# Turning tokens and slots by DMA in fp16 parts, and taking all logits ahead of dispatch

## The chip, the cores and the metric

The kernel runs on one core of a Trainium2 chip. The metric is the device time of one execution in microseconds. The engines are TensorE (PE, with its weight loads as PEld), VectorE (DVE), ScalarE (ACT), GpSimd (POOL) and SyncE (SP), which issues the transfers. They run their own instruction lists and meet at semaphores.

## What is computed

The input is x, 32 batches of 256 tokens with 128 features. Three stages follow each other, each with its residual:

```
x = x + 0.5 * ffn(layernorm(x))      # soft mixture of experts, stage 1
x = x + mixer(layernorm(x))          # state-space scan with a gate, the middle
x = x + 0.5 * ffn(layernorm(x))      # the same mixture again, stage 2

ffn(x):
  xn = rms_norm(x, gamma_x); se = rms_norm(slot_embeds, gamma_slot)   # 8 x 64 = 512 slots
  logits   = xn @ se.T                                                # 256 x 512 per batch
  dispatch = softmax(logits over tokens); slots = dispatch.T @ xn     # 512 x 128
  h = gelu(slots @ w1); processed = h @ w2                            # hidden 512
  combine  = softmax(logits over slots); out = combine @ processed
```

The mixer normalizes, projects to u and z, convolves u along time with a response of 256 steps per feature, gates with silu(z), projects and clips.

## The kernel before

Everything stays in SBUF. A batch is two tiles of 128 tokens (TT = 2), its slots are four tiles (ST = 4), the hidden width four tiles (HT = 4). The batches go through a software pipeline written out by hand: each engine runs `ffn_body` or `body1`/`body2` for step i, and in one step the batches i+3 (normalized tokens), i+2 (logits), i+1 (dispatch into slots), i (hidden and projection) and i-1 (combine and update of x) are worked on side by side. Stage 1 has base 0 and carries the input side of the mixer with it, stage 2 has base NB = 32 and carries the mixer's output side. Between them the convolution runs with large loads of response matrices.

Precision is kept by parts: a value is split into a high part and the rest, and `split3` (L317 to L321) makes three matmuls of the parts. For hidden and logits the parts are f32r.

PE's order within a step of stage 1 is: hidden of batch i (12 wide matmuls), logits of i+2 (6 wide), mixer turn, combine of i-1, logits by slot of i+2 (`logits_by_slot`, L1091, for the column maxima), dispatch of i+1 (24 matmuls, L1118), first projection, `less_colmax` (L1099, which adds the negated column maxima onto the logits in PSUM), second projection, four transposes of the slots (L1219), third projection, two transposes of the tokens (`turn_tokens`, L1184), mixer projection, fourth projection. In stage 2 the turn and the projection of the gated product (`turn_gated`, `project_gated`) stand around and between the hidden matmuls instead of the mixer's work.

The turned slots come out in PSUM; ACT copies the high part (`sTh`, L667) and DVE subtracts to the low part (`sTl`, L969). The turned tokens go the same way (`xTh` L673, `xTl` L984). DVE further takes row maxima (L924), column maxima (L936, then `ncm`, `ncolmax`), the slots' division (L948, L950), normalization (`xn`, L959) and the update of x (L883). `floor_var` (L843) is the floored variance. POOL makes powers (`scale_x`, L521), the parts of the tokens (`xnh`, `xnl`) and of the combine weights (`E_cp`, L542, L544), mixer inputs, the residual, and early in stage 1 the sums of the response.

SP's queue holds the input loads, then for each batch one DMA transpose of the combine weights (`transpose_weights`, L364, 16 blocks of 128x128 fp16), early response loads, in stage 2 the stores. DMAs of one engine are issued in the order of its list.

Of the kernel before, what the change touches and what calls it, by code (L numbers as in the profile page):

```python
# [49 lines left out]
P = 128  # L50
# [6 lines left out]
WIDE = 32768.0  # L57
SHIFT = math.log(HALF)
# [3 lines left out]
def macaron_kernel(nc, x_in, A_log, B_param, C_param, log_dt, in_w, in_b, out_w, out_b,  # L62
# [17 lines left out]
    KP = 384  # L80
    XCH = 8
# [7 lines left out]
    with ctx:  # L89
# [98 lines left out]
        b2 = sb("b2", [P, 1], F32, setup)  # L188
        rb = sb("rb", [P, 1], F32, setup)
# [55 lines left out]
        seT_ps, se_s, w1h_s, w1_s = (sem(n) for n in ("seT_ps", "se_s", "w1h_s", "w1_s"))  # L245
# [10 lines left out]
        xn_s, xT_ps, xTh_s, xT_s = (sem(n) for n in ("xn_s", "xT_ps", "xTh_s", "xT_s"))  # L256
        xnh_s, xnp_s = sem("xnh_s"), sem("xnp_s")
        LT_ps, L_ps = sem("LT_ps"), sem("L_ps")
        cmax_s, ncm_s, ncmax_s, rmax_s, nrmax_s = (sem(n) for n in ("cmax_s", "ncm_s", "ncmax_s", "rmax_s", "nrmax_s"))
# [8 lines left out]
        slots_s = sem("slots_s")  # L268
        sT_ps, sTh_s, sT_s = (sem(n) for n in ("sT_ps", "sTh_s", "sT_s"))
# [28 lines left out]
        def h_bank(k):  # L298
            return (bankA[:, :], bankS[:, 0, :], bankS[:, 1, :], bankP[:, :])[k]

# [57 lines left out]
        def _(sp):  # L358
# [40 lines left out]
            for n in range(NB):  # L399
                transpose_weights(0, n)  # L400
# [17 lines left out]
            for n in range(NB):  # L418
                transpose_weights(NB, n)
                if n > 1:  # L420
                    sp.wait_ge(x_s, NB + n - 1)
                    store(n - 2)
# [6 lines left out]
        def _(pool):  # L429
# [36 lines left out]
            def w1_parts():  # L466

                pool.wait_ge(w_w1, 32)
                link(pool.tensor_tensor(w1g[:, :], raw_w1[:, :], gxcol[:, :].to_broadcast([P, HID]), ALU.mult))
                pool.wait_ge(w1h_s, 1)  # L470
                pool.tensor_tensor(w1l[:, :], w1g[:, :], w1h[:, :].bitcast(F32), ALU.subtract).then_inc(w1_s, 1)
# [52 lines left out]
            def xn_parts(base, i, par, has):  # L524
# [5 lines left out]
                if has(3):  # L530
                    pool.wait_ge(xn_s, i + (base + 4))
                    if has(1):
                        pool.wait_ge(slots_ps, i + (base + 2))
                    pool.tensor_tensor(xnh[:, nxt, :, 0:D], xn[:, :, :],  # L534
                                       zero[:, :].unsqueeze(2).to_broadcast([P, TT, D]), ALU.add).then_inc(xnh_s, 1)
                    pool.wait_ge(xnh_s, i + (base + 4))
                    pool.tensor_tensor(xnl[:, nxt, :, :], xn[:, :, :], xnh[:, nxt, :, 0:D], ALU.subtract)\
                        .then_inc(xnp_s, 1)
# [21 lines left out]
            def body1(i, par, has):  # L560
                ffn_scale(0, i, par, has)
# [6 lines left out]
                if i_is(i, -2):  # L568
                    pool.wait_ge(b2_s, 1)
                    pool.tensor_tensor(rb[:, :], b2[:, :], mhalf[:, 0:1], ALU.pow).then_inc(rb_s, 1)  # L570
                    w1_parts()
# [23 lines left out]
            def body2(i, par, has):  # L595
# [10 lines left out]
                ffn_scale(NB, i, par, has)  # L606
                if has(4):
                    residual(i, has)
                xn_parts(NB, i, par, has)
# [8 lines left out]
        def _(act):  # L618
# [11 lines left out]
            act.activation(w1h[:, :], raw_w1[:, :], ACT.Copy, scale=gxcol[:, 0:1]).then_inc(w1h_s, 1)  # L630
# [14 lines left out]
            def gelu(base, i, tiles):  # L645
                for k in tiles:
                    act.wait_ge(h_ps[k], i + (base + 1))
                    act.activation(hT[:, k, :], h_bank(k), ACT.Gelu).then_inc(gelu_s[k], 1)  # L648

            def combine_weights(base, i, has):  # L650
                act.wait_ge(nrmax_s, i + (base + 3))
                if has(1):
                    act.wait_ge(Ecl_s, i + (base + 2))
                for t in range(TT):
                    act.activation(E_c[:, t, :], bankL[:, t, :], ACT.Exp, bias=nrowmax[:, t:t + 1]).then_inc(Ec_s[t], 1)  # L655

            def exps_and_copies(base, i, has):
                if has(2):
                    if has(1):
                        act.wait_ge(slots_ps, i + (base + 2))  # L660
                    for t in range(TT):
                        act.wait_ge(Ld_ps[t], i + (base + 3))
                        e = act.activation(E_dh[:, t, :], bankL[:, t, :], ACT.Exp)  # L663
                    e.then_inc(Edh_s, 1)
                if has(1):
                    act.wait_ge(sT_ps, i + (base + 2))
                    act.activation(sTh[:, :], bankS[:, 0, :], ACT.Copy).then_inc(sTh_s, 1)  # L667
                if has(2):
                    for t in range(TT):
                        act.activation(bankL[:, t, :], bankL[:, t, :], ACT.Exp).then_inc(Ed_s[t], 1)  # L670
                if has(3):
                    act.wait_ge(xT_ps, i + (base + 4))
                    act.activation(xTh[:, :], bankT[:, base // NB, 0:SEQ], ACT.Copy).then_inc(xTh_s, 1)  # L673
# [6 lines left out]
            def body1(i, par, has):  # L680
                if has(0):
                    gelu(0, i, range(HT))
# [3 lines left out]
                if has(2):  # L686
                    combine_weights(0, i, has)
                exps_and_copies(0, i, has)
# [12 lines left out]
            def body2(i, par, has):  # L701
                if has(3):
                    act.wait_ge(ygT_ps, i + 4)
                    act.activation(mT[:, 0:SEQ], bankT[:, 0, 0:SEQ], ACT.Copy).then_inc(ygT_s, 1)
                if has(0):
                    gelu(NB, i, range(HT))
                if has(2):
                    combine_weights(NB, i, has)
                exps_and_copies(NB, i, has)
# [15 lines left out]
        def _(dve):  # L725
# [8 lines left out]

            for h in range(2):
                dve.memset(xnh[:, h, :, D:D + 1], 1.0)
# [14 lines left out]
            dve.tensor_scalar(ms[:, :], ss[:, :], 1.0 / D, RMS_EPS * RMS_EPS / D, ALU.mult, ALU.max).then_inc(se_floor, 1)  # L751

            def slots_scale():
# [3 lines left out]
                for s in range(ST):  # L757
                    e = dve.tensor_scalar(se_n[:, s, :], se_n[:, s, :], sef[:, s:s + 1], None, ALU.mult)
                e.then_inc(se_row, 1)

            def slots_parts():
# [3 lines left out]
                dve.tensor_tensor(sel[:, :], bankA[:, :], seh[:, :].bitcast(F32), ALU.subtract).then_inc(se_s, 1)  # L765
# [50 lines left out]
            def proc_bound():  # L816
# [3 lines left out]
                link(dve.tensor_tensor(b2[:, :], w2max[:, :], bankS[:, 0, D:D + 1], ALU.mult))  # L820
                dve.tensor_scalar(b2[:, :], b2[:, :], D * 1.01 / (WIDE * WIDE), 1e-30, ALU.mult, ALU.max)\
                   .then_inc(b2_s, 1)

            def w2_scale():

                dve.wait_ge(rb_s, 1)
                dve.wait_ge(w_w2, 16)
                dve.tensor_scalar(w2s[:, :, :], raw_w2[:, :, :], rb[:, 0:1], None, ALU.mult).then_inc(w2_s, 1)
# [57 lines left out]

            def ffn_body(base, i, par, has):
# [397 lines left out]
```

## Time and profile before

| | |
|---|---|
| median of 3 runs | 975.34 us (975.29 to 977.07) |
| profiled execution | 975.31 us |
| its span, first to last instruction | 973.1 us |
| PE / PEld | 906.5 (93%) / 832.9 (86%) us busy |
| DVE / ACT / POOL | 746.6 (77%) / 677.6 (70%) / 526.3 (54%) us busy |
| mean granted clock | 0.971 |

Busy time is a share of the span. Matmuls are pipelined, so the distance from one start to the next is what a matmul costs, and the duration printed is longer. "Idle before" names the engine whose signal ended a wait.

### The profile page before, as it was taken

The page shows a single profiled execution, that of the slowest core. Times are in us where ns is not written, and L with a number is a line of the kernel's source. Part 1 is how long each engine was busy: PE and PEld are TensorE (multiplying, and loading weights), DVE is VectorE, ACT ScalarE, POOL GpSimd, SP SyncE. Part 2 cuts the span into 40 slices and gives each one's busy share as a digit, 9 for nine tenths or more (in the row PEclk, how much of TensorE's full clock was granted, in tenths as well). Part 3 has the DMA queues.
Part 4 walks back from the last instruction along what each step waited for, and adds up shares of the span by engine and source line. Part 5 has one row for each costly group of instructions (what it writes and reads, how often), then busy time and mean ns, then how long its engine had stood idle before and what let it go on. Part 6 is the DMA issues. An engine that isn't in the chain of part 4 may idle for free.

```text
span 973.1 us, 24230 instructions
## 1 busy us (share of the span) xinstructions
PE 906.5 (93%) x8853; PEld 832.9 (86%) x8853; DVE 746.6 (77%) x1981; ACT 677.6 (70%) x1130; POOL 526.3 (54%) x629
## 2 busy tenths in 40 slices
PE   2789999999999999999874699999999999999997
PEld 2679889999999999999774588999999999999987
DVE  4868887877787778776452778888888888888873
ACT  3568877778777777777343467777777777777763
POOL 3667886555655565555303555666555555666530
PEclk9899999999999999999978699999999999999999
DMA  8312213432342112221693122122222221222222
GB/s 197 74 24 44 44 26 72 86 79 57 79 86 43 34 31 43 43 38 27 152 261 88 22 44 50 41 52 54 54 54 51 51 54 41 45 54 54 54 56 39
DMA packets 186955, 60.83 MB, mean 63 GB/s; under 512 B 135457, under 2 KB 186785, under 8 KB 186913
## 3 DMA queue, kind: packets, MB, share of 16 engines
q1 hardware_dynamic: 186480, 60.14, 29.4%
q8 instruction: 27, 0.44, 0.2%
q10 hardware_dynamic: 432, 0.13, 0.1%
q14 instruction: 16, 0.12, 0.0%
HBM read 22.31 MB, written 4.39 MB: 27 GB/s over the span
## 4 chain that ended last, share of the span: by engine, by line
PE 85%; DVE 7%; issue 4%; POOL 2%; ACT 1%; DMA 1%; DVEq 0%; POOLq 0%; ACTq 0%
PE bankP L1128 22%; PE bankS L1118 8%; PE bankA L1019 5%; PE bankL L319 3%; PE bankL L321 3%; PE bankL L320 3%; PE bankT L1091 3%; PE bankS L319 3%; PE bankS L320 3%; PE bankS L321 3%; PE bankL L1099 3%; PE bankS L1219 3%; PE bankA L1022 3%; PE bankT L1174 2%; PE bankA L319 2%
## 5 line engine op out<-in xcount | busy, mean ns | idle before, releaser
L1128 PE MATMUL bankP<-w2s,hT 128*128 128x128 f32 x2048 | 275.5, 278 | 0.0
L1128 PEld LDWEIGHTS bankP<-w2s,hT 128*128 128x128 f32 x2048 | 248.2, 192 | 0.0
L521 POOL TENSOR_TENSOR scale_x<-floor_var,mhalf 128x2 f32<-128x2 f32 x64 | 44.8, 701 | 224.6 <-DVE floor_var L843 224.3
L544 POOL TENSOR_TENSOR E_cp<-E_c,E_cp 128x1024 f16<-128x1024 f32 x64 | 137.1, 2142 | 5.1
L924 DVE TENSOR_REDUCE rowmax<-bankL 128x2 f32<-128x1024 f32 x64 | 78.4, 1225 | 68.4 <-PE bankL L321 68.3
L663 ACT ACTIVATE E_dh<-bankL 128x512 f16<-128x512 f32 x128 | 69.5, 595 | 78.6 <-PE bankL L1099 78.6
L655 ACT ACTIVATE E_c<-bankL,nrowmax 128x512 f32<-128x512 f32 x128 | 80.9, 683 | 38.6 <-DVE nrowmax L926 38.1
L655 ACT ACT_TABLE_LOAD x61 | 78.3, 1283 | 34.5 <-DVE nrowmax L926 33.9
L936 DVE TENSOR_REDUCE colmax<-bankT 128x4 f32<-128x1024 f32 x64 | 78.3, 1224 | 16.2 <-PE bankT L1091 14.6
L978 DVE TENSOR_TENSOR E_dl<-bankL,E_dh 128x512 f16<-128x512 f32 x128 | 82.1, 683 | 2.6 <-ACT bankL L670 1.6
L534 POOL TENSOR_TENSOR xnh<-xn,zero 128x256 f16<-128x256 f32 x64 | 39.4, 615 | 82.3 <-DVE xn L959 82.2
L1019 PE MATMUL bankA<-proch,E_cT 128*128 128x129 f16 x1024 | 80.2, 220 | 2.5 <-issue 2.5
L648 ACT ACT_TABLE_LOAD x62 | 79.5, 1283 | 1.1
L1019 PEld LDWEIGHTS bankA<-proch,E_cT 128*128 128x128 f16 x1024 | 63.9, 97 | 12.0 <-issue 11.4
L648 ACT ACTIVATE hT<-bankS 128x512 f32<-128x512 f32 x128 | 69.7, 599 | 2.9 <-PE bankS L321 2.5
L542 POOL CAST E_cp<-E_c 128x1024 f16<-128x1024 f32 x64 | 66.6, 1040 | 9.2 <-ACT E_c L655 9.2
L670 ACT ACTIVATE bankL<-bankL 128x512 f32<-128x512 f32 x128 | 69.0, 578 | 0.0
L667 ACT ACTIVATE sTh<-bankS 128x512 fp32r<-128x512 f32 x64 | 38.2, 597 | 36.3 <-PE bankS L1219 36.3
L969 DVE TENSOR_TENSOR sTl<-bankS,sTh 128x512 fp32r<-128x512 f32 x64 | 44.0, 687 | 20.9 <-ACT sTh L667 20.9
L319 PE MATMUL bankL<-seh,xTh 128*128 128x512 f32 x128 | 52.7, 412 | 2.8 <-DVE xTl L984 2.8
L1099 PE MATMUL bankL<-identb,ncolmax 128*128 128x128 bf16 x512 | 39.4, 220 | 15.6 <-DVE ncolmax L943 15.5
L319 PE MATMUL bankS<-sTh,w1h 128*128 128x512 f32 x128 | 53.8, 421 | 0.0
(307 smaller groups left out, 2577.0 us busy)
## 6 DMA issues: line engine op xcount, KB each, us to landing
toep_early<-resp_dram SPq DMA_DIRECT2D x20, 512.0 KB, 5.3
toep_late<-resp_dram SPq DMA_DIRECT2D x12, 512.0 KB, 7.1
x<-in_L_attn_x SPq DMA_DIRECT2D x8, 512.0 KB, 7.3
out_x<-x SPq DMA_DIRECT2D x32, 128.0 KB, 1.8
E_cT<-E_cp SPq DMA_TRANSPOSE x64, 4.3
raw_w<-in_L_ffn_w SPq DMA_DIRECT2D x2, 256.0 KB, 6.3
raw_se<-in_L_ffn_slot_embeds SPq DMA_DIRECT2D x1, 256.0 KB, 6.4
resp_dram<-raw_w SPq DMA_DIRECT2D x1, 192.0 KB, 2.8
```

Of the source, the lines that this page charges most:

```text
L319: eng.matmul(out_ap, ah, bh, start=True, stop=False)
L544: pool.tensor_tensor(E_cp[:, par, 1, :, :], E_c[:, :, :], E_cp[:, par, 0, :, :], ALU.subtract)\
L648: act.activation(hT[:, k, :], h_bank(k), ACT.Gelu).then_inc(gelu_s[k], 1)
L655: act.activation(E_c[:, t, :], bankL[:, t, :], ACT.Exp, bias=nrowmax[:, t:t + 1]).then_inc(Ec_s[t], 1)
L663: e = act.activation(E_dh[:, t, :], bankL[:, t, :], ACT.Exp)
L670: act.activation(bankL[:, t, :], bankL[:, t, :], ACT.Exp).then_inc(Ed_s[t], 1)
L924: dve.reduce_max(rowmax[:, :], bankL[:, :, :], AX).then_inc(rmax_s, 1)
L936: dve.reduce_max(colmax[:, :], LT, AX).then_inc(cmax_s, 1)
L978: e = dve.tensor_tensor(E_dl[:, t, :], bankL[:, t, :], E_dh[:, t, :], ALU.subtract)
L1019: pe.matmul(out_bank[:, t, 0:D + 1], E_cT[:, nxt, hl, t, s, :], proch[:, s, :], start=(s == 0 and hl == 0), stop=False, skip_group_check=True)
L1118: e = pe.matmul(dst[:, 0:cols], ed[:, t, s * P:(s + 1) * P], xp[:, nxt, t, 0:cols], start=(s % 2 == 0 and n == 0 and t == 0), stop=(n == 2 ...
L1128: e = pe.matmul(bankP[:, s * D:(s + 1) * D], hT[:, k, s * P:(s + 1) * P], w2s[:, k, :], start=(k == 0 and s == 0), stop=(k == HT - 1), ski ...
```

## The change

Slots and tokens are no longer turned on PE. POOL splits the slots into two fp16 parts (`slp`), and SP turns these by one DMA transpose of 8 blocks into `sT`; the tokens' two fp16 parts, which exist for dispatch already, are laid out in one padded tile `xnp` and turned by one transpose of 5 blocks into `xT`. SP's queue now takes per step: slots of i+1, weights of i+1, tokens of i+3. The fp16 parts need scales, so `seh`, `sel`, `w1h`, `w1l` become fp16 and `lscale`, `hscale` and their relatives undo them in the activations and in the maxima. ACT's copies of the high parts and DVE's subtractions of the low parts go; DVE takes over the copy of the turned gated product in stage 2.

The order changes too. PE: hidden (tiles in the order 1, 2, 0, 3), logits tile by tile with a semaphore each, dispatch, logits by slot, combine, first projection, `less_colmax`, the mixer turn, the other projections. DVE: both row maxima (one per tile), statistics, slots, variance, column maxima, update of x and normalization.

```diff
+            def transpose_slots(base, n):
+                if base + n > 0:
+                    sp.wait_ge(h_ps[HORDER[-1]], base + n)
+                sp.wait_ge(slp_s, base + n + 1)
+                sp.dma_start_transpose(sT[:, :, :, :].rearrange("p a s n -> p (a s) n"),
+                                       slp[:, :, :, :].rearrange("p a s d -> p (a s d)")).then_inc(sT_s, 16)
+            def transpose_tokens(base, n):
+                if base + n > 0:
+                    sp.wait_ge(LT_ps, base + n)
+                sp.wait_ge(xnp_s, base + n + 1)
+                sp.dma_start_transpose(xT[:, :, :], xnp[:, n % 2, XPAD:XPAD + 5 * D]).then_inc(xT_s, 16)
+            def turns(base, i):
+                if 0 <= i + 1 < NB:
+                    transpose_slots(base, i + 1)
+                    transpose_weights(base, i + 1)
+                if 0 <= i + 3 < NB:
+                    transpose_tokens(base, i + 3)
-            for n in range(NB):
-                transpose_weights(0, n)
+            for n in range(-2, NB):
+                turns(0, n - 1)
...
+            def slot_parts(base, i, has):
+                if has(1):
+                    pool.wait_ge(slots_s, i + (base + 2))
+                    pool.tensor_tensor(turn[:, :], zero[:, 0:1], zero[:, 1:2], ALU.add)
+                    pool.tensor_copy(slp[:, 0, :, :], slots_n[:, :, :]).then_inc(slh_s, 1)
+                    pool.wait_ge(slh_s, i + (base + 2))
+                    pool.tensor_tensor(slp[:, 1, :, :], slots_n[:, :, :], slp[:, 0, :, :], ALU.subtract)\
+                        .then_inc(slp_s, 1)
...
             def ffn_body(base, i, par, has):
...
                 if has(2):
-                    dve.wait_ge(L_ps, i + (base + 3))
-                    dve.reduce_max(rowmax[:, :], bankL[:, :, :], AX).then_inc(rmax_s, 1)
+                    for t in range(TT):
+                        row_maxima(base, i, t)
                 if side:
                     stats(i + 3)
                     dve.wait_ge(bn_s, i + (NB + 4))
+                if has(1):
+                    dve.wait_ge(slots_ps, i + (base + 2))
+                    dve.reciprocal(rslot[:, :, :], slot_ps[:, :, :, 0]).then_inc(rslot_s, 1)
...
+                if has(3):
+                    variance(base, i, nxt)
                 if has(2):
                     dve.wait_ge(LT_ps, i + (base + 3))
                     dve.reduce_max(colmax[:, :], LT, AX).then_inc(cmax_s, 1)
...
                 if has(2):
-                    logits(base, i, has)
-                if side and first:
-                    turn_mixer(i, has)
+                    for t in range(TT):
+                        logits(base, i, t, has)
+                if has(1):
+                    dispatch(base, i, nxt, has)
+                if has(2):
+                    logits_by_slot(base, i, has)
                 if has(-1):
                     combine(base, i, nxt, has)
-                if has(2):
-                    logits_by_slot(base, i, has)
-                if has(1):
-                    dispatch(base, i, nxt, has)
                 if has(0):
                     project(base, i, 0)
                 if has(2):
                     for t in range(TT):
                         less_colmax(base, i, t)
+                if side and first:
+                    turn_mixer(i, has)
                 if has(0):
                     project(base, i, 1)
-                if has(1):
-                    pe.wait_ge(slots_s, i + (base + 2))
-                    for s in range(ST):
-                        e = pe.transpose(bankS[:, 0, s * P:(s + 1) * P], slots_n[:, s, :], ident[:, :])
-                    e.then_inc(sT_ps, 1)
-                if has(0):
                     project(base, i, 2)
-                if has(3):
-                    turn_tokens(base, i, has)
```

## Rows read from the trace of the kernel before

**Rows 1.** The page: busy time by engine, and the granted clock in 40 slices.
```profile
PE 906.5 (93%) x8853; PEld 832.9 (86%) x8853; DVE 746.6 (77%) x1981; ACT 677.6 (70%) x1130; POOL 526.3 (54%) x629
...
PEclk9899999999999999999978699999999999999999
```
**Rows 2.** The page: chain of work that ended last, by engine.
```profile
PE 85%; DVE 7%; issue 4%; POOL 2%; ACT 1%; DMA 1%; DVEq 0%; POOLq 0%; ACTq 0%
```
**Rows 3.** Busy time by stretch, a step of each stage: engines, PEclk, DMA share, GB/s.
```profile
766.81:779.73 12.92, 12.92 (x124) 11.88 (x123) 11.32 (x28) 9.71 (x17) 7.76 (x10) 1.00 0.25 51
262.59:276.42 13.83, 13.83 (x133) 12.89 (x132) 11.01 (x34) 10.73 (x19) 7.78 (x10) 1.00 0.36 76
```
**Rows 4.** Timeline of PE in a stage 1 step: start, duration, engine, line, operation.
```profile
262.59 0.48 PE L319 MATMUL bankA<-sTh,w1h 128*128 128x512 f32 x1
...
267.77 0.39 PE L1022 MATMUL bankA<-procl,E_cT 128*128 128x128 f16 x4
267.99 0.62 PE L1019 MATMUL bankA<-proch,E_cT 128*128 128x129 f16 x8
...
269.21 0.64 PE L1118 MATMUL bankS<-xnh,E_dh 128*128 128x129 f16 x8
...
271.54 0.61 PE L1099 MATMUL bankL<-identb,ncolmax 128*128 128x128 bf16 x8
...
272.93 0.60 PE L1219 MATMUL bankS<-ident,slots_n 128*128 128x128 f32 x4
```
**Rows 5.** Timeline of PE in a stage 2 step that starts at 766.81.
```profile
768.42 0.60 PE L1174 MATMUL bankT<-outT,mT 128*128 128x128 f32 x4
...
775.90 0.61 PE L1099 MATMUL bankL<-identb,ncolmax 128*128 128x128 bf16 x8
```
**Rows 6.** Timeline of DVE in the stage 1 step.
```profile
269.40 1.22 DVE L936 TENSOR_REDUCE colmax<-bankT 128x4 f32<-128x1024 f32 x1 [0.48 <-PE bankT L1091]
...
270.94 0.16 DVE L943 TENSOR_TENSOR ncolmax<-ncm 128x4 bf16<-128x4 f32 x1
...
271.23 0.69 DVE L950 TENSOR_TENSOR slots_n<-bankS,rslot 128x512 f32<-128x512 f32 x1
```
**Rows 7.** Timelines of POOL and DVE at 85 and 117 us.
```profile
85.48 2.08 POOL L497 TENSOR_TENSOR powers<-powers 128x512 f32<-128x512 f32 x2
...
117.46 0.70 POOL L521 TENSOR_TENSOR scale_x<-floor_var,mhalf 128x2 f32<-128x2 f32 x1
...
85.56 1.22 DVE L926 TENSOR_SCALAR nrowmax<-rowmax 128x2 f32<-128x2 f32 x1
...
118.04 0.16 DVE L943 TENSOR_TENSOR ncolmax<-ncm 128x4 bf16<-128x4 f32 x1
```
**Rows 8.** Timeline of DVE in the stage 2 step.
```profile
769.13 0.42 DVE L912 TENSOR_TENSOR upd<-bankT,xm 128x256 f32<-128x256 f32 x1 [0.46 <-PE bankT L1174]
...
771.85 1.23 DVE L924 TENSOR_REDUCE rowmax<-bankL 128x2 f32<-128x1024 f32 x1 [0.35 <-PE bankL L321]
```
**Rows 9.** The page: DMA issues, count and median us to landing.
```profile
E_cT<-E_cp SPq DMA_TRANSPOSE x64, 4.3
```
**Rows 10.** The start: a stretch's busy times, SP's input loads, PE's first logits and hidden.
```profile
26.00:28.00 2.00, 2.00 (x6) 1.52 (x6) 1.25 (x5) 0.00 (x0) 1.92 (x3) 0.50 0.50 125
...
12.38 10.24 SPq L380 DMA_DIRECT2D x<-in_L_attn_x  x6
...
16.04 0.62 PE L319 MATMUL bankL<-seh,xTh 128*128 128x512 f32 x1
...
34.60 0.50 PE L319 MATMUL bankA<-sTh,w1h 128*128 128x512 f32 x1 [1.16 <-DVE sTl L969]
```
**Rows 11.** Timeline of PE: first hidden matmuls of batches 3 and 7.
```profile
79.76 0.48 PE L319 MATMUL bankA<-sTh,w1h 128*128 128x512 f32 x1
...
138.00 0.48 PE L319 MATMUL bankA<-sTh,w1h 128*128 128x512 f32 x1
```
**Rows 12.** Timeline of PE near the end of stage 2.
```profile
945.48 0.61 PE L1099 MATMUL bankL<-identb,ncolmax 128*128 128x128 bf16 x8 [1.98 <-DVE ncolmax L943]
```

More of the change, by code:

```diff
@@ L416, in _ @@
                     load_toeplitz(c, part)
-            for n in range(NB):
-                transpose_weights(NB, n)
+            for n in range(-2, NB):
+                turns(NB, n - 1)
                 if n > 1:
@@ L560, in body1 @@
             def body1(i, par, has):
+                slot_parts(0, i, has)
                 ffn_scale(0, i, par, has)
@@ L681, in body1 @@
                 if has(0):
-                    gelu(0, i, range(HT))
+                    gelu(0, i, HORDER)
+                if has(2):
+                    combine_weights(0, i, has)
+                    slot_weights(0, i, has)
                 if has(-2):
@@ L686, in body1 @@
                 if has(2):
[L687 to L688 removed]
+                    exact_slot_weights()
                 if has(-2):
@@ L919, in ffn_body @@
                     dve.wait_ge(mixed, i + 4)
-                if first and i_is(i, -3):
-                    slots_scale()
                 if has(2):
-                    dve.wait_ge(L_ps, i + (base + 3))
-                    dve.reduce_max(rowmax[:, :], bankL[:, :, :], AX).then_inc(rmax_s, 1)
-                    dve.wait_ge(rmax_s, i + (base + 3))
-                    dve.tensor_scalar(nrowmax[:, :], rowmax[:, :], -1.0, SHIFT, ALU.mult, ALU.add).then_inc(nrmax_s, 1)
-                if first and i_is(i, 1):
-                    in_scale()
-                if first and has(3):
-                    variance(base, i, nxt)
+                    for t in range(TT):
+                        row_maxima(base, i, t)
                 if side:
@@ L962, in ffn_body @@
                     e.then_inc(xn_s, 1)
-                if has(-1):
+                if not first and has(-1):
                     update_x(base, i)
-                if first and has(-1):
-                    dve.wait_ge(x_s, i)
-                if has(1):
-                    dve.wait_ge(sTh_s, i + (base + 2))
-                    dve.tensor_tensor(sTl[:, :], bankS[:, 0, :], sTh[:, :].bitcast(F32), ALU.subtract).then_inc(sT_s, 1)
                 if first and has(-1):
@@ L1083, in logits_by_slot @@
                     pe.wait_ge(inT_s, 1)
-                if first and has(-2):
-                    pe.wait_ge(mT_s, i - 1)
                 if first and has(-3):
+                    pe.wait_ge(mT_s, i - 2)
                     pe.wait_ge(z_s, i - 2)
@@ L1193, in ffn_body @@
                 if has(0):
-                    hidden(base, i, has, range(2))
+                    hidden(base, i, has, HORDER[:2])
                 if side and not first:
```

212 lines of the change are left out of this document (118 added, 94 removed).

## The prediction, made before the change was run

> **What bounds the kernel now.** I read the busy shares first: TensorE 93% of the span, its clock at the full 2.4 GHz (9 or 10 tenths) outside the start, the middle and a few slices [rows 1]. The chain of waits says the same, 85% on PE [rows 2]. Then the two token-mixture stages step by step: one step (one batch) takes 13.83 us in stage 1 and 12.92 us in stage 2, and PE is busy in all of it; DVE has 11.0 and 11.3 us of work, ACT 10.7 and 9.7, POOL 7.8 and 7.8 [rows 3]. So in the steady steps the end is set by the sum of PE's instructions, and a shorter PE list helps until the next chain comes due. The reader is to see how near that chain is: in a stage 1 step that starts at 262.59, DVE has the negated column maxima ready at 271.10 (270.94 + 0.16), and PE's matmuls that subtract them (`less_colmax`) start at 271.54 [rows 4, 6]. Only 0.44 us of slack. The profiled span is 973.1 us and the execution 975.31, so 2.2 us lie around the span; the median of the runs shown is 975.34, the same. 0.2% (2 us) is about what a measurement can tell from no change.
>
> **PE's own list.** Removed per step: the turn of the slots, four f32 transposes, 0.44 us (272.93 to 273.37, four at 111 ns) and the two of the tokens, 0.22 by the same price [rows 4]. The 18 wide matmuls (12 hidden, 6 logits) run in 6.62 us from 262.59 to 269.21 together with other work; each takes 233 ns at f32r. In fp16 four matmuls of 128 columns take 0.22 us (267.77 to 267.99), so 512 columns cost between 4 x 53.3 = 213 and 222 ns; I take 216, 0.31 us less per step. Column logits 4 x 24 ns, 0.1. Sum 1.07: PE alone would need 12.8 us in stage 1 and 11.8 in stage 2.
>
> **What is late next, stage 1.** Count from the step's start. Hidden and logits 18 x 0.216 + 0.08 = 3.97, dispatch 1.39 (ends 5.36), then 0.20 until DVE sees it. DVE now does the slots first: reciprocal 0.20 (271.02 to 271.23), product 0.61 to the next start [rows 6], variance 0.46 (three small operations with two waits), and only then the column maximum with its three small operations, 1.26 + 0.44 + 0.08 for the wait (269.40 to 271.18) [rows 6]. That is 8.61. PE arrives at 5.36 + 0.44 (column logits) + 1.36 (combine, 24 matmuls at 57 ns) + 0.94 (first projection: 271.54 - 269.21 less 1.39) = 8.10, so it waits 0.5 us. Before, `less_colmax` stood at 271.54 - 262.59 = 8.95. The column logits were moved up 1.3 us, but the slots product that was put ahead of the maximum eats it.
>
> **A wait that the change adds.** POOL now copies and subtracts the slots (`slot_parts`) in exactly this stretch. The trace shows what that does to DVE's small operations on SBUF: at 85.56 the negation of the row maxima, 0.17 us elsewhere, took 1.22, until POOL's 512-column operation of 85.48 was through; but POOL's power (117.46 to 118.16) let DVE's tensor_tensor of 118.04 pass in 0.16 [rows 7]. So one large POOL operation blocks, the power does not. The copy (half of a 128x1024 cast, 0.54) starts as DVE reaches `floor_var`: +0.3; the subtraction (1.1) ends about when `ncm` starts: 0 to 0.4. I take 0.29 in all: `less_colmax` at 8.9. After it PE had 276.42 - 271.54 = 4.88; less the transposes 0.44 and 0.14 (the two tokens' until the mixer's matmuls), plus the mixer turn 0.43 that now stands here: 4.73. Step 13.63, **0.20 less**. Bounds: 13.34 with no block; 14.1, slower by 0.3, with both blocks in full (0.55 and 0.2).
>
> The Trainium skill ("SBUF — State Buffer", section "SBUF: two separate sides") states that DVE and GpSimd share one port pair as an exclusive lock held for a whole instruction. The row at 85.56 agrees; the power's row at 118.04 is a case where it cost nothing. By the rule alone the power too would block, and the stage 1 step would be 14.1.
>
> **Stage 2.** The gated product's projection started at 1.61 after the step's start [rows 5] and starts at 1.51 now (six fp16 matmuls of 216 ns before it), ends at 1.87; `upd` follows at 2.2. Before, `upd` to row maximum took 769.13 to 771.85 = 2.72 [rows 8]; it overlaps POOL, 1.8 to 2.4 now. Row maxima in two halves from 4.1 (0.66 each, 0.1 and 0.3 between) end at 5.85, statistics 6.35, slots 7.16, variance behind the copy 7.9, column maximum and the rest 9.65. Before: 775.90 - 766.81 = 9.09 [rows 5]. PE had 12.92 - 9.09 = 3.83 left after it, less 0.66 of transposes 3.17: step 12.82, **0.10 less**; bounds 12.4 (PE arrives at 8.67) and 13.3. ACT loses the two copies and is ahead of both; the copy of the gated product that DVE takes over (0.4) lies before `upd` and is hidden by the wait for PE.
>
> **The transposes on SP's queue.** The weights' transpose, 16 blocks of 128x128, lands 4.3 us after its issue [rows 9], and the DMA share of a stage 2 step, 0.25 x 12.92 = 3.2 us [rows 3], less about 0.45 for a store, gives its packets 2.75 us; the fixed part is thus 1.5. Slots have 8 blocks: 2.9 us, tokens 5: 2.4; neither is in the trace; the ends are 1.5 and 4.3, and I take the proportional values, since the packets' share is measured. In stage 1 the slot parts are ready at 8.3, landed at 11.2, needed at 13.63: hidden, and at 4.3 too. In stage 2 ready at 9.1, landed 12.0, needed 12.9: hidden with 0.9 us, and not hidden at 4.3. Queued behind the slots' wait on SP are the weights (needed a step later) and the tokens: issued at about 12.2, landed by 15, needed by 15.5 to 16.3.
>
> **The starts pay.** Tokens of batch 0 were turned on PE while the input was still coming: logits at 16.04, first hidden matmul at 34.60. SP issues its six last input loads from 12.38 to 22.6, and DMA is busy to 26.9 (half of 26 to 28) [rows 10]. The first token transpose stands behind them on one queue: 26.9 + 0.9 + 0.5 = 28.3, **12.3 late**. From there in a chain: logits at 1.2 GHz 2.6, maxima, variance, column maximum and normalization 4.0, POOL 1.3, transpose 2.4: second logits at 38.5; + 2.6 + 2.0 dispatch, + 1.0, POOL 1.8, transpose 2.9 gives hidden(0) at 48.9, **+14.3**. (If only the issue holds them, 25.1, and 3.2 less.) The Trainium skill ("DMA: Bandwidth & Descriptors", section "Two DMAs through the same engine are not ordered") says that descriptors within one queue of an engine start in order, which is the case I take; no row here shows a transpose behind loads.
>
> Set-up steps: hidden(0) to hidden(3) took 45.2 us [rows 10, 11]. Now the first is 11.7 (no combine, and DVE's reading of the input weights falls into the wait), the second 14.5 (column maxima 1.6 later by `in_scale`), the third 17.2 (POOL's `gains`, 7 us, push the slot parts to 12.5): 43.4, -1.8. Hidden(3) to hidden(7), 79.76 to 138.00, 58.2 us [rows 11], has the response sums on POOL: POOL's list would be 13.1 (its work in those steps of before) + 1.8 + 0.85 of waiting = 15.75 us, longer than PE's; 4 x 15.75 = 63.0, **+4.8**. Next step -0.6. Stage 2's start takes the same two transposes and POOL parts on its chain: +2.9, and -0.5 back.
>
> **Sum** (span): +14.3 - 1.8 + 4.8 - 0.6 = +16.7; stage 1 steady 21 x 0.20 = -4.2; its end -1.2 (two steps by PE's list); stage 2 start +2.4; steady 27 x 0.10 = -2.7; its end -3.0, of which 1.98 is the wait at 945.48 that goes [rows 12]. Total +8.0: span 981.1, with the 2.2 around it **983.3**.
>
> **Rivals.** (a) *The maxima are no wait*: DVE's chain comes earlier than I sum it or PE's combine covers it. With half of my waits (0.8 and 0.98 us) gone the steps are 13.2 and 12.3 us: 21 x 0.4 = 8 and 27 x 0.49 = 13 less, **962**. For it: 11 us of DVE work in a 13 us step. Against: the slots product before the maximum is written in the order. (b) *PE keeps its own list*, no wait at all: 12.8 and 11.8, another -21, **941**. (c) *The slots' transpose becomes the bound in stage 2*: it decides from 3.8 us of landing time on; at 4.3, as for 16 blocks, the step is 9.2 + 4.3 - 0.1 = 13.4, 27 x 0.58 = +16, **999**, slower. For it: every transpose in the trace took at least 4.3 [rows 9], and three now share a queue. Against: half the packets. (d) *The starts don't pay*: the first transpose overtakes the loads; 3 to 12 us less, **975**, no change.
>
> **How the numbers follow.** Forecast case 0.50 (own range 975 to 995, from the port's bounds), (a) 0.18, (b) 0.07, (c) 0.17, (d) 0.08. Faster: (a), (b), half of (d), a little of the forecast: 0.32. Same 0.11. Slower 0.57. The range takes in (a) and (c): 958 to 1002.
>
> **What would show it.** The first logits at about 28 us, not 16; hidden(0) near 49. PE idle ahead of `less_colmax`, released by DVE's `ncolmax`, about 0.8 us a step in stage 1 and 1.0 in stage 2. `floor_var` at 0.4 us or more. Steps of 13.6 and 12.8. Steps under 13.2 or no PE idle at all would make it wrong, as would PE waiting for `sT` at the hidden matmuls in steady steps.

## The result, and the profile after the change

The changed kernel takes 1013.27 us (median of 4, 1012.8 to 1015.29) against 976.21 us (975.29 to 977.25) for the kernel before, run beside it: ratio 1.038, 95% interval 1.0363 to 1.0403. So it is 3.8% slower. The forecast was 983.3 in a range of 958 to 1002: slower was right, the size was not, and the time lies outside the range. The profiled execution after has a span of 1013.2 us, 40.1 more than the 973.1 before, where the forecast had 8.0 more. It is the slowest of the four, 2 us above their median. One execution in this document, of e1_low_cast (2221.22 us), was in a slow state and is left out of every figure.

The page after: busy time by engine, the granted clock (PEclk), and the chain of waits, of which this page gives only 42% of the span, as [rows 1, 2]:

```profile
PE 854.2 (84%) x8469; PEld 683.0 (67%) x8469; DVE 761.9 (75%) x2025; ACT 665.0 (66%) x969; POOL 646.6 (64%) x824
...
PEclk8789999999999999999978579999999999999999
...
PE 22%; DVE 15%; issue 2%; DMA 1%; SPq 1%; ACT 1%; POOL 0%; POOLq 0%; DVEq 0%
```

PE lost 52 us of work, as the change meant it to, and is busy 84% of the span, not 93%. POOL has 120 us more. A step of each stage, as [rows 3] (length, then PE, PEld, DVE, ACT and POOL busy, PEclk, DMA share, GB/s):

```profile
261.29:275.42 14.13, 13.04 (x127) 10.45 (x124) 11.89 (x34) 10.71 (x17) 9.55 (x13) 1.00 0.48 103
804.31:817.38 13.07, 12.02 (x119) 9.76 (x118) 11.00 (x29) 9.43 (x13) 9.59 (x13) 1.00 0.42 83
```

The waits of PE in all (us, times, longest):

```profile
PE bankL L1164 <- DVE ncolmax L1024: 72.9, 64, 3.2
PE bankL L343 <- DMA xT<-xnp: 23.3, 6, 13.9
...
PE bankS L343 <- DMA sT<-slp: 11.1, 6, 4.0
PE bankP L343 <- DVE procl L969: 8.4, 24, 1.3
```

The first was forecast. The last was not, and it costs more than it shows. The stage 1 step on PE's timeline (start, duration, engine, line, operation), as [rows 4]:

```profile
261.29 0.38 PE L343 MATMUL bankS<-sT,w1h 128*128 128x512 f16 x1
...
263.01 0.38 PE L345 MATMUL bankA<-sT,w1l 128*128 128x512 f16 x1
263.71 0.39 PE L343 MATMUL bankP<-sT,w1h 128*128 128x512 f16 x1 [0.32 <-DVE procl L969]
...
270.73 0.61 PE L1164 MATMUL bankL<-identb,ncolmax 128*128 128x128 bf16 x8 [0.77 <-DVE ncolmax L1024]
...
275.42 0.38 PE L343 MATMUL bankS<-sT,w1h 128*128 128x512 f16 x1
```

The fp16 matmuls follow each other every 0.216 us, as taken. But from 263.01 to 263.71 there are 0.70 us: 0.48 lost at the last hidden tile. DVE and then POOL in the same step:

```profile
260.98 1.94 DVE L923 TENSOR_SCALAR mix_var<-new_mv 128x2 f32<-128x2 f32 x1
...
262.98 0.68 DVE L969 TENSOR_TENSOR procl<-bankP,proch 128x512 f16<-128x512 f32 x1
...
268.34 0.17 DVE L908 TENSOR_SCALAR floor_var<-mean_var 128x2 f32<-128x2 f32 x1
268.42 1.22 DVE L1017 TENSOR_REDUCE colmax<-bankT 128x4 f32<-128x1024 f32 x1
269.67 0.71 DVE L1021 TENSOR_SCALAR ncm<-colmax,lshift 128x4 f32<-128x4 f32 x2
```

```profile
260.77 2.13 POOL L601 TENSOR_TENSOR E_cp<-E_c,E_cp 128x1024 f16<-128x1024 f32 x1
...
268.36 0.62 POOL L592 CAST slp<-slots_n 128x512 f16<-128x512 f32 x1
269.06 1.16 POOL L594 TENSOR_TENSOR slp<-slots_n,slp 128x512 f16<-128x512 f32 x1
```

`mix_var`, two elements per partition, takes 1.94 us: it starts 0.2 us after POOL's subtraction of the combine weights (L601) and ends with it. `procl` (the low part of `processed`) stands behind it, and PE's last hidden tile waits for `procl`. Before the change the same two operations met only at their ends. DVE and POOL before, in the step that starts at 262.59:

```profile
263.04 0.38 DVE L858 TENSOR_SCALAR mix_var<-new_mv 128x2 f32<-128x2 f32 x1
```

```profile
261.25 2.14 POOL L544 TENSOR_TENSOR E_cp<-E_c,E_cp 128x1024 f16<-128x1024 f32 x1
```

There `mix_var` came 1.79 us after the subtraction began and lost 0.2 us. After the change DVE's list no longer has `sTl` ahead of it; `mix_var` comes 0.21 us after the start and loses 1.8. The second hold: `ncm` takes 0.71 us and ends 0.16 us after POOL's subtraction of the slots, which is through at 270.22. In stage 2 the same pair stands at 813.14 (`ncm` 0.71) and 812.53 (POOL, 1.15); PE waits 1.05 us there and starts `less_colmax` 9.89 us after the step's start.

The start on PE, as [rows 10]:

```profile
28.99 0.61 PE L343 MATMUL bankL<-seh,xT 128*128 128x512 f16 x1 [13.93 <-DMA xT<-xnp]
...
39.58 0.61 PE L343 MATMUL bankL<-seh,xT 128*128 128x512 f16 x1 [4.04 <-DMA xT<-xnp]
...
50.21 0.61 PE L343 MATMUL bankS<-sT,w1h 128*128 128x512 f16 x1 [2.24 <-DMA sT<-slp]
```

Where the 40 us are, by the start of the hidden matmuls h of a batch in us (h0 to h31 in stage 1, s0 to s31 in stage 2):

| stretch | before | after | difference | forecast |
|---|---|---|---|---|
| start to h0 | 34.60 | 50.21 | +15.6 | +14.3 |
| h0 to h3 | 45.2 | 49.8 | +4.6 | -1.8 |
| h3 to h8 | 72.2 | 76.6 | +4.4 | +4.2 |
| h8 to h29, 21 steps | 290.4 | 296.6 | +6.2 | -4.2 |
| h29 to s2 | 143.5 | 147.4 | +3.9 | +1.2 |
| s2 to s29, 27 steps | 348.9 | 353.5 | +4.6 | -2.7 |
| s29 to the end | 38.3 | 39.2 | +0.9 | -3.0 |

At the end of stage 1 a third hold shows. In the step from h29, which is 14.94 us long, `ncm` at 481.13 takes 1.90 us: POOL's subtraction of the slots is followed there by its cast of the combine weights (481.97 to 483.01), and `ncm` ends with that. PE waits 1.60 us. Near the end of stage 2 the same happens at 981.84.

### The profile page after: what moved, and what is told of

Read it like the earlier page. It is cut to its first block and busy times, and to the rows that moved or that the text cites. A ratio compares the mean times of both kernels' runs of the same rounds, so it can differ in the third digit from the quotient of the medians.

```text
span 1013.2 us, 23689 instructions
## 1 busy us (share of the span) xinstructions
PE 854.2 (84%) x8469; PEld 683.0 (67%) x8469; DVE 761.9 (75%) x2025; ACT 665.0 (66%) x969; POOL 646.6 (64%) x824
## 5 line engine op out<-in xcount | busy, mean ns | idle before, releaser
L722 ACT ACTIVATE E_dh<-bankL,lscale 128x512 f16<-128x512 f32 x128 | 81.0, 684 | 178.3 <-PE bankL L1164 178.3
L601 POOL TENSOR_TENSOR E_cp<-E_c,E_cp 128x1024 f16<-128x1024 f32 x64 | 136.2, 2128 | 5.1
L955 DVE TENSOR_REDUCE rowmax<-bankL 128x1 f32<-128x512 f32 x128 | 87.9, 686 | 56.1 <-PE bankL L345 56.0
L714 ACT ACTIVATE E_c<-bankL,nrowmax,lscale 128x512 f32<-128x512 f32 x128 | 93.2, 774 | 47.4 <-DVE nrowmax L957 39.3
L1164 PE MATMUL bankL<-identb,ncolmax 128*128 128x128 bf16 x512 | 39.2, 220 | 72.9 <-DVE ncolmax L1024 72.9
L583 POOL TENSOR_TENSOR xnp<-xn,zero 128x256 f16<-128x256 f32 x64 | 39.2, 612 | 73.3 <-issue 57.1
L707 ACT ACTIVATE hT<-bankS,hscale 128x512 f32<-128x512 f32 x128 | 81.6, 684 | 6.2 <-PE bankS L345 5.4
L727 ACT ACTIVATE bankL<-bankL,lscale 128x512 f32<-128x512 f32 x128 | 79.7, 671 | 0.0
L594 POOL TENSOR_TENSOR slp<-slots_n,slp 128x512 f16<-128x512 f32 x64 | 73.9, 1155 | 5.1
L1184 PEld LDWEIGHTS bankS<-xnp,E_dh 128*128 128x128 f16 x1024 | 63.7, 99 | 19.0 <-issue 5.3
L1184 PE MATMUL bankS<-xnp,E_dh 128*128 128x129 f16 (+1 forms) x1024 | 69.1, 222 | 2.4 <-ACT hT L707 2.4
L343 PE MATMUL bankL<-seh,xT 128*128 128x512 f16 x128 | 50.8, 397 | 23.4 <-DMA xT<-xnp 23.3
```

What stands on the lines that cost most here:

```text
L601: pool.tensor_tensor(E_cp[:, par, 1, :, :], E_c[:, :, :], E_cp[:, par, 0, :, :], ALU.subtract)\
L707: act.activation(hT[:, k, :], h_bank(k), ACT.Gelu, scale=hscale[:, 0:1]).then_inc(gelu_s[k], 1)
L722: e = act.activation(E_dh[:, t, :], bankL[:, t, :], ACT.Exp, scale=lscale[:, 0:1])
L727: act.activation(bankL[:, t, :], bankL[:, t, :], ACT.Exp, scale=lscale[:, 0:1]).then_inc(Ed_s[t], 1)
L955: dve.reduce_max(rowmax[:, t:t + 1], bankL[:, t, :], AX).then_inc(rmax_s[t], 1)
L1164: e = pe.matmul(bankL[:, t, s * P:(s + 1) * P], ncolmax[:, s:s + 1].to_broadcast([P, P]), identb[:, :], start=False, stop=True, skip_group ...
```

## The experiments

Theory A: in the steady steps POOL's long operations hold DVE's small ones, at two places, and PE waits behind both; the start is late by the queue of the input loads. The rivals: ACT, whose operations each became 90 ns longer, sets the steps (B); the sum of DVE's own work sets them; the transposes set them. The code below is shortened; "..." and notes in brackets stand for lines not shown. Steps are given as stage 1 / stage 2; after the change 14.12 / 13.06, before 13.83 / 12.92. Ratios are to the kernel before, run on the same chip.

**e1_low_cast**

```
-pool.tensor_tensor(slp[:, 1], slots_n, slp[:, 0], ALU.subtract).then_inc(slp_s, 1)
+pool.tensor_tensor(turn, zero[:, 0:1], zero[:, 1:2], ALU.add)
+pool.tensor_copy(slp[:, 1], slots_n).then_inc(slp_s, 1)
```

> The slots' low part is not computed: a second copy stands where POOL's subtraction stood (with one more single-column operation before it), so the outputs lack the low half. Theory A (POOL's subtraction holds DVE's ncm, 0.71 us where 0.24 was before): ncm takes 0.24 to 0.30 again, the wait at less_colmax falls from 0.77 to 0.30 us in stage 1 and from 1.05 to 0.6 in stage 2, steps of 13.65 and 12.6 us, 51 steps x 0.46 = 23 us less: about 990. Theory B (ACT's operations, each 90 ns longer with a scale read from SBUF, set the step): no change, 1011 to 1014. If a copy holds DVE as a subtraction does: ncm stays at 0.5 or more and under 8 us are won.

988.7 us, ratio 1.0124 (1.0086 to 1.0162). This kernel leaves out the slots' low part, so its outputs lack it. Steps 13.77 / 12.70, ahead of `less_colmax` 0.41 and 0.69 us of waiting. On DVE:

```profile
262.25 0.36 DVE L1021 TENSOR_SCALAR ncm<-colmax,lshift 128x4 f32<-128x4 f32 x2
```

So 0.35 us of `ncm` is POOL's subtraction, and the steps fall by just that. The rest of its growth from 0.24 stays. What differs in the instruction is that it now reads `lshift` from SBUF where it had a constant; no run tries that alone. Rival B falls, since the steps got shorter with ACT's operations as long as before. That a copy holds DVE less than a subtraction doesn't follow, since `ncm` starts as the copy ends.

**e2_colmax_first**: in DVE's body the column maxima (L1015 to L1024) stand ahead of the slots (L1002 to L1008) and the variance.

> DVE takes the column maxima before the slots' product and the variance, in both stages, as before the change. Theory A (the product and POOL's subtraction stand between PE and its column maxima): no wait at less_colmax, stage 1 step 14.11 - 0.77 = 13.34. But the slots leave 1.6 us later: in stage 2 issued 11.1 us after the step's start, landed 3.3 later at 14.4, so hidden waits and the step is 14.2, 1.1 more. 22 x -0.77 and 28 x +1.1: 1013 + 14 = 1027. Theory C (slack everywhere, the order doesn't matter): 1010 to 1015. Theory D (the queue has room, only the maxima matter): both steps fall, 1013 - 17 - 28 = 968.

1108.47 us, ratio 1.1376 (1.1341 to 1.1411): far worse than any theory had it. Steps 14.6 / 15.5 in the mean. SP, then PE, in two steps of stage 2:

```profile
731.85 1.24 SPq L396 DMA_TRANSPOSE sT<-slp  x1
...
746.51 1.24 SPq L396 DMA_TRANSPOSE sT<-slp  x1
```

```profile
735.29 0.39 PE L343 MATMUL bankS<-sT,w1h 128*128 128x512 f16 x1 [2.61 <-DMA sT<-slp]
...
749.88 0.39 PE L343 MATMUL bankS<-sT,w1h 128*128 128x512 f16 x1 [2.56 <-DMA sT<-slp]
750.74 0.63 PE L343 MATMUL bankS<-sT,w1h 128*128 128x512 f16 x1
```

PE hardly waits at `less_colmax` any more (13.3 us in 9 waits), but 133.6 us in all for `sT`. This is my rival (c): the slots' chain (product, POOL's parts, a transpose that PE sees 3.4 us after its issue) is the bound once it starts late. I had priced it in stage 2 at 14.2, and had missed it in stage 1, where the slots are issued 11.2 us after the step's start and PE waits 1.2 us too. And in some steps the wait is followed by a second cost. Behind the wait of 2.61 us the matmuls stay at 0.38 us and the step has a granted clock of 1.00 and takes 14.6; behind that of 2.56 they take 0.63 from the third on, the clock is 0.50 from 750.5 to 752.0, and the step takes 16.3. Of the 27 steps from s2 to s29, 15 are of the long kind. The change's order, slots ahead of the maxima, is needed with these transposes.

**e3_loads_late**

```
+for c in range(2): load_x(c)
 for n in range(-2, NB):
     turns(0, n - 1)
+    if n == 0:
+        for c in range(2, XCH): load_x(c)
```

> The six last input loads are issued after the first slots' transpose instead of ahead of the first tokens' transpose. Theory A (the transpose of batch 0 stands behind the loads' issue on SP and their packets): first logits at 18 to 20 us instead of 28.99, everything behind it 9 to 11 us earlier, time 1002 to 1004. Rival (the transpose's own fixed time or POOL's parts make the start late): first logits above 26, less than 3 us won.

1006.76 us, ratio 1.0316 (1.0286 to 1.0345). On PE:

```profile
18.15 0.61 PE L343 MATMUL bankL<-seh,xT 128*128 128x512 f16 x1 [3.19 <-DMA xT<-xnp]
...
40.48 0.61 PE L343 MATMUL bankS<-sT,w1h 128*128 128x512 f16 x1 [1.89 <-DMA sT<-slp]
```

First logits 10.8 us earlier and hidden(0) 9.7: the queue order is the cause of the late start. The other 6 us up to before's 34.60 were not taken apart; the transposes and POOL's parts lie on that chain. The time is 3 us above what was expected. The loads now go in one lump, issued from 42.17 to 49.84, and the slots' transpose issued behind them at 50.89 takes 6.0 us to land; PE waits 2.28 us for it at 56.95. The step behind, hidden(1) to hidden(2), takes 16.9 us and not 15.2. That 1.7 is the clock: the wait for the maxima in this step is 3.12 us in both runs, but PE is busy 1.70 us longer at a lower granted clock (0.70 from 56.95 to 59, 0.63 to 62, 1.00 from there on). After the change, then this run:

```profile
66.85:82.09 15.24, 12.12 (x119) 9.78 (x117) 11.53 (x36) 10.00 (x15) 5.49 (x8) 1.00 0.33 62
```

```profile
56.95:73.89 16.94, 13.82 (x118) 10.22 (x118) 10.45 (x33) 8.45 (x13) 4.73 (x7) 0.90 0.37 74
```

**e4_mix_early**

```
     mixer_stats(i)
     dve.wait_ge(mbn_s, i)
+    dve.tensor_tensor(turnv, zero[:, 0:1], zero[:, 1:2], ALU.add)
+    mixer_variance(i, nxt, has)
 ...  (E_dl)
-    mixer_variance(i, nxt, has)
```

> DVE computes the mixer's variance ahead of the low half of the slot weights (E_dl) and so before POOL's long subtraction of the combine weights. Theory A (mix_var held 1.8 us by it makes procl late, PE waits 0.32 us for it at the last hidden tile): the wait goes, stage 1 steps of 13.8 us, 25 x 0.32 = 8 us less, about 1005. Rival (PE only arrives earlier at the column maxima and waits there: DVE's chain sets the step by its own sum): PE waits 1.1 us at less_colmax, steps stay at 14.1, 1012 to 1014.

1003.3 us, ratio 1.0276 (1.0245 to 1.0308). Steps 13.65 / 13.06. Nearly the whole gap of 0.48 us goes (0.47), more than the 0.32 that the waits showed, and PE's wait for the maxima stays at 0.77. DVE, then POOL:

```profile
268.61 0.57 DVE L924 TENSOR_SCALAR mix_var<-new_mv 128x2 f32<-128x2 f32 x1
...
269.17 1.00 DVE L927 TENSOR_SCALAR nmean<-new_mv 128x2 f32 x1
```

```profile
268.49 0.67 POOL L587 TENSOR_TENSOR xnp<-xn,xnp 128x256 f16<-128x256 f32 x1
269.10 1.05 POOL L600 CAST E_cp<-E_c 128x1024 f16<-128x1024 f32 x1
```

The small operations are still held, by shorter ones of POOL and in a place where DVE had 1.03 us to spare (its wait ahead of `E_dl` after the change); a copy holds too (`nmean`, 1.00).

**e5_psum_maxima**

```
-colmax = sb("colmax", [P, ST], F32)
-ncm = sb("ncm", [P, 2, ST], F32)
+ncm1 = sb("ncm1", [P, ST], F32)
+colmax = bankS[:, 0, 2 * SC:2 * SC + ST]
+ncm = (bankS[:, 1, 2 * SC:2 * SC + ST], ncm1[:, :])
```

> The column maxima and one of their two scaled copies are written to spare columns of PSUM (bankS) instead of SBUF; nothing else changes, the slots' low part is computed. Theory A (POOL's subtraction holds only DVE operations whose tensors are all in SBUF): ncm takes 0.36 us as in e1_low_cast where after the change it takes 0.71; steps of 13.77 and 12.70, 51 steps x 0.35 = 18 us less, 994 to 997. Rival (an operation that reads PSUM is held too, its scalar and its output being in SBUF): ncm 0.7, 1011 to 1014.

997.55 us, ratio 1.023 (1.0206 to 1.0254). Steps 13.77 / 12.87. DVE, then POOL:

```profile
306.62 0.21 DVE L1022 TENSOR_SCALAR ncm<-bankS,lshift 128x4 f32<-128x4 f32 x1
306.87 0.16 DVE L1025 TENSOR_TENSOR ncolmax<-bankS,ncm 128x4 bf16<-128x4 f32 x1
```

```profile
305.87 1.15 POOL L595 TENSOR_TENSOR slp<-slots_n,slp 128x512 f16<-128x512 f32 x1
```

The subtraction runs, complete, and DVE's operations pass beside it: reading one input from PSUM is enough, though `lshift` and the output of the `ncm` shown are in SBUF. So it isn't POOL's time that costs, it is where DVE's input lies. In stage 2 the win is 0.19, not 0.36: the clipped update (`updc`, L992, shown as `sig`) takes 0.80 us there (793.15 to 793.95), where it took 0.43, and the row maxima come later. It starts 0.08 us after POOL's product for the gate (`mT`, L663, 793.07 to 793.79) and ends 0.16 after it, where it used to start 0.44 later: another hold of the same kind.

**e6_const_scale**

```
-dve.tensor_scalar(lscale, gmax, 1.0 / 16.0, 1e-30, ALU.mult, ALU.max)
+dve.tensor_scalar(lscale, gmax, 0.0, 1.0, ALU.mult, ALU.max)
 (f2 likewise; scale=lscale, scale=hscale in ACT's operations: scale=1.0)
```

> The scales of the logits and of the hidden layer are fixed at 1, so ACT's exponentials and gelus take a constant instead of a scale read from SBUF; the same function is computed with other roundings. Theory A (ACT is ahead of PE and DVE in every step): E_dh takes 595 ns instead of 684, E_c and gelu fall by as much, but steps stay at 14.12 and 13.06, 1011 to 1014. Theory B (ACT's chain sets the steps): seven operations x 0.09 = 0.6 us a step less, 51 x 0.6 = 30 us, about 983. In between, for the one on the path from less_colmax: 0.18 us a step, 1004.

1014.52 us, ratio 1.0388 (1.0359 to 1.0416), steps 14.09 / 13.06, though `E_dh` takes 596 ns instead of 684:

```profile
L722 ACT ACTIVATE E_dh<-bankL 128x512 f16<-128x512 f32 x128 | 69.6, 596 | 207.8 <-PE bankL L1164 207.8
```

ACT's wait for `less_colmax` grows from 178.3 to 207.8 us instead. Rival B is out for good.

**e7_variance_late**: `variance` (L1011) stands behind the column maxima.

> DVE computes the variance (three operations, 0.35 to 0.4 us) behind the column maxima instead of ahead of them. Theory A (ncm ends when POOL's subtraction of the slots ends, and that starts by the slots, not by the maxima): the column maxima come 0.35 us earlier, ncm is held 0.35 us longer (1.1), the wait at less_colmax stays at 0.77 and 1.05: 1011 to 1014. Rival (DVE's operations add up, as my forecast summed them): 0.38 less in each of 51 steps, 19 us, about 994.

1016.67 us, ratio 1.042 (1.0392 to 1.0449): no gain. Steps 13.99 / 13.25 in the mean. DVE:

```profile
307.55 1.21 DVE L1015 TENSOR_REDUCE colmax<-bankT 128x4 f32<-128x1024 f32 x1
308.80 1.04 DVE L1019 TENSOR_SCALAR ncm<-colmax,lshift 128x4 f32<-128x4 f32 x2
```

The maxima come earlier by the variance's 0.35 us, and `ncm` is held 0.33 longer, 1.04 us. Its end hangs on POOL's subtraction (308.53 to 309.69), and that on the slots. Adding up DVE's durations, as my forecast did, gives 0.35 us a step here that isn't there.

The mean of stage 1 hides two kinds of steps, 13.62 and 14.38 us, that take turns. `ncm` takes 1.04 in both. The difference is the other hold; DVE, then POOL:

```profile
300.37 2.10 DVE L925 TENSOR_SCALAR mix_var<-new_mv 128x2 f32<-128x2 f32 x1
...
314.65 0.17 DVE L925 TENSOR_SCALAR mix_var<-new_mv 128x2 f32<-128x2 f32 x1
```

```profile
300.31 2.14 POOL L601 TENSOR_TENSOR E_cp<-E_c,E_cp 128x1024 f16<-128x1024 f32 x1
...
314.72 2.16 POOL L601 TENSOR_TENSOR E_cp<-E_c,E_cp 128x1024 f16<-128x1024 f32 x1
```

Where `mix_var` starts 0.06 us behind the subtraction it takes 2.10 us, and PE waits 0.59 for `procl`; where it starts 0.07 us ahead it takes 0.17, and PE doesn't wait. One program thus shows the hold with and without, 0.76 us of step apart. What makes stage 2 0.19 longer was not followed.

**e8_gains_early**

```
-if i_is(i, 1): gains()
+if i_is(i, -3): gains()       (behind xn_parts)
-    if n == 0: for c in range(2, XCH): load_x(c)
+    if 0 <= n < 3: for c in range(2 + 2 * n, 4 + 2 * n): load_x(c)
```

> The six last input loads go two each behind the transposes of the first three steps, and POOL's gains (7 us) move from the fourth step to the first, where POOL waits 6.7 us for the maxima. Theory A: first logits at 18.2 as in e3_loads_late, hidden(1) to hidden(2) back from 16.9 to 15.2 us, hidden(2) to hidden(3) from 17.9 to about 15 (before the change 15.2): 1006.8 - 1.7 - 2.9 = 1002. Rival (column maxima, clock or transposes set these steps, not POOL's list): hidden(2) to hidden(3) stays above 17, 1005 to 1007.

1002.02 us, ratio 1.0263 (1.0238 to 1.0289). Hidden(2) to hidden(3) takes 14.92 instead of 17.9: there POOL's list was the bound. Hidden(0) to hidden(1) takes 14.2 instead of e3's 16.5, as PE no longer waits there for `sT`. Hidden(1) to hidden(2) doesn't come back; it takes 17.2 us:

```profile
65.87 0.61 PE L1170 MATMUL bankL<-identb,ncolmax 128*128 128x128 bf16 x8 [3.12 <-DVE ncolmax L1030]
66.32 4.53 PE L1200 MATMUL bankP<-w2s,hT 128*128 128x128 f32 x24
```

`in_scale`, seven operations of DVE from 61.22 to 64.0, stands ahead of the column maxima (its third, of one column, takes 1.20 us beside POOL's subtraction at 61.86); PE idles 3.12 us. After the change it idled as long in this step and the step took 15.2; what is new are the 24 projections behind, which take 4.53 us and take 2.90 at 2.4 GHz. So the loss is again the clock, here behind the wait for the maxima.

**e9_together** has e4, e5 and e8 and `in_scale` behind the column maxima; **e10_together_var_late** has the variance behind them too.

> All the single remedies together: maxima in PSUM (e5), mixer variance early (e4), loads two a step and gains early (e8), and in_scale (2.7 us of DVE) behind the column maxima instead of ahead of them. If they add up: from the span of 1013.2, start -10.1, the first three steps -2.5 (clock), -3 (in_scale) and -3 (gains), stage 1 step 14.12 - 0.48 - 0.35 = 13.29 in 24 steps -20, stage 2 step 12.87 (as in e5) in 28 steps -5: 969 to 972, under the kernel before (975). Rival (each uncovers the slots' transpose or POOL's list behind it): stage 1 steps of 13.6 or more, 980.

972.83 us, ratio 0.9968 (0.9956 to 0.998); steps 13.28 / 12.87. They add up (969 to 972 was expected), but for the first steps: hidden(1) to hidden(2) falls to 13.2, but DVE then waits for the last two loads (2.13 us, until 75.30), and hidden(2) to hidden(3) is 17.7 again.

> e9 and the variance behind the column maxima. Theory A: with ncm no longer held by POOL, the 0.35 us now count: stage 1 step 12.95 (PE's own list is 12.8), stage 2 stops where the slots' transpose lands, issued 12.1 us before the next hidden minus 3.3, step 12.65 to 12.7: 970 - 24 x 0.34 - 28 x 0.2 = 956 to 960. Rival (the variance comes too late for POOL's scale and so for the tokens' transpose): PE waits for xT at the logits, steps as in e9, 968 to 972.

962.29 us, ratio 0.9856 (0.9834 to 0.9878): 1.4% faster than the kernel before, with every part of the computation in it, and 2 us above the 956 to 960 expected. A step of each stage, and PE's waits in the whole run:

```profile
252.83:265.76 12.93, 12.87 (x126) 10.53 (x125) 11.34 (x35) 10.52 (x17) 9.50 (x13) 1.00 0.54 114
745.00:757.70 12.70, 12.31 (x118) 9.60 (x118) 10.51 (x29) 9.43 (x15) 9.80 (x13) 1.00 0.44 85
```

```profile
PE bankL L1172 <- DVE ncolmax L1028: 22.6, 35, 2.5
...
PE bankS L345 <- DMA sT<-slp: 12.8, 11, 2.9
```

The same edit that won nothing at `ncm` in e7 wins 0.35 us a step of stage 1 here, and 0.17 of stage 2. In stage 1 PE waits for nothing: its own list is 12.93. In stage 2 it waits 0.32 us for `ncolmax` (at 755.47), and its weight loads wait 0.3 for `sT` and 0.4 for `xT`: both chains are now at the bound.

## Why the prediction was wrong, point by point

- **PE's own list, 12.8 and 11.8**: right within 0.2. In e10 stage 1 runs at 12.93 with PE busy 12.87. In stage 2 PE is busy 12.02 of the step after the change, and no run comes down to its list: e10 stops at 12.70.
- **`less_colmax` at 8.9 after the step's start**: came at 9.44, with PE waiting 0.77 (forecast 0.8). The step that failed is one that isn't in the sum at all, so was put at nothing: `procl` behind `mix_var`. POOL's subtraction of the combine weights was in the trace before too, and the forecast looked for POOL blocking DVE only where the change put a new operation of POOL. It costs 0.48 us a step (e4; e7's two kinds of steps). The whole miss is 0.49 (14.12 against 13.63), 10.4 us over 21 steps; that the two agree so well is partly luck, as the maxima and `ncm` took 0.24 more than forecast, and the variance (0.35, not 0.46) and smaller terms as much less.
- **The wait beside POOL that the change adds, 0.29 in all**: mis-sized, and at the other place. `floor_var`, given +0.3, took 0.17 (it began 0.02 us ahead of the copy; what let it pass was not tried); `ncm`, given 0 to 0.4, was held 0.35 (e1, e5), and 0.12 more come with its operand in SBUF, which wasn't seen. In stage 2 nothing had been added for `ncm`, and 0.24 of its 0.25 us a step are the difference (9.89 against 9.65): 7 us.
- **hidden(0) to hidden(3), -1.8**: +4.6. The forecast's first step of 11.7 took 16.64: PE waits 2.19 us for the maxima, its hidden matmuls run at 1.2 GHz until 56, and in this execution the 24 projections too (4.53 us; 2.90 in e4, whose step is 13.75). The clock at 1.2 GHz was priced for the logits of the start and nowhere else. The steps forecast at 14.5 and 17.2 took 15.24 and 17.88.
- **The start, +14.3**: +15.6; first logits at 28.99 (forecast 28.3), and e3 shows the cause. **Hidden(3) to hidden(8), +4.2**: +4.4. These two were right.
- **The transposes**: slots 3.3 us from issue to landing and tokens 2.9 (forecast 2.9 and 2.4). The forecast's fixed part of 1.5 us was too small: the three medians after the change, 2.9, 3.3 and 4.5 us for 5, 8 and 16 blocks, lie on an estimate of 2.2 us and 0.145 a block. They are hidden in steady steps, as said, with about 0.5 us to spare in stage 2. At the end of stage 2 they show: `sT` holds PE 1.50 us at 998.80, and `ncolmax`, behind an `ncm` of 1.90, 1.60 at 984.07, where the forecast had the 1.98 of [rows 12] go without anything in its place: the -3.0 of the end became +0.9. The end of stage 1, forecast at -1.2 and held in the same way, gave +0.8; the start of stage 2, forecast at +2.4, about +3.0. In stage 2's fourth step PE waits 1.02 us for `xT`.
- **Rivals.** (a), (b) and (d) fell. (c), at 999 the nearest, gave too small a time by the wrong mechanism: the transpose was not the bound. It was real all the same, as e2 shows, one order of DVE's work away.

What is held and what passes, by the rows: `mix_var`, `nmean` and `ncm` on SBUF are held (1.94, 1.00, and 0.71 or 1.04 in e7), `ncm` on PSUM is not (0.21 in e5), nor are the reductions from PSUM (1.22). Not every DVE operation on SBUF is held: the aggregation of the statistics takes its usual 0.24 us beside POOL's subtraction of the slots (e10, `mean_var` at 260.86, POOL 260.12 to 261.28). And not every POOL operation holds: `ncolmax` takes 0.16 at 270.42, within POOL's power of 270.17 to 270.86. That row settles what [rows 7] couldn't, where DVE's operation began only 0.12 us before the power ended.

A rule of the Trainium skill ("SBUF — State Buffer", section "SBUF: two separate sides") was weighed in the prediction: the pair of ports that DVE and GpSimd share is taken by one of them for a whole instruction. It goes on to say which DVE operations ask for it, those in a two-port mode or with two SBUF inputs (the latter only against a GpSimd operation that reads SBUF). The rows of `ncm` agree, 0.71 on SBUF and 0.21 from PSUM. The power's row does not: `ncolmax` has two SBUF inputs, the power reads SBUF, and `ncolmax` passed in 0.16.

## What to carry to other kernels

Before work is handed to POOL, write down for each long subtraction, product or copy of POOL, old ones too, which of DVE's small scalings, sums and products with all tensors in SBUF can start within it: such an operation can end only when POOL's does, however small it is, and what stands behind it on DVE moves with it. Redo this for the new times: here an old POOL operation became costly because DVE came to it earlier. Where such an operation is on the path, put its input on PSUM (e5) or the operation elsewhere in DVE's order (e4); shortening what stands ahead of it wins nothing while it is held (e7), and won its full 0.35 us in stage 1 once it was free (e10). A transpose by DMA has to be issued early enough for its landing and ahead of bulk loads on its queue, and where PE waits for it some 2.6 us, the slower clock can come on top, as it did in 15 of 27 steps of e2.

## What was not expected of the hardware

- An activation with its scale from SBUF takes 684 ns where one with a constant takes 596 (128x512, e6), 88 ns more each; `E_c` 774 against 685. The two small DVE operations of `ncm` take 0.36 together with a second operand from SBUF, and took 0.24 with a constant.
- A two-element operation of DVE took up to 2.10 us beside POOL; `ncm` and the reductions were not held while they read PSUM, and the aggregation of the statistics was not held on SBUF either.
- A PE idle of 2.1 to 3.1 us was followed by 1.2 GHz in some executions and not in others: behind the same wait of 2.19 us the 24 projections took 4.53 us after the change and 2.90 in e4, and behind 3.12 us 4.53 in e8 and 2.90 in e3. What decides between the two stays open.
